# First graph layer in the edge sort: one chain of 64 batches, or two interleaved chains over turns of four steps

## The chip, the cores and the metric

The kernel runs on one core of one Trainium2 chip. The core has a tensor engine (PE), which multiplies matrices into PSUM, a vector engine (DVE), a scalar engine (ACT), GpSimd (POOL), which here computes almost nothing and issues indirect DMAs, and SyncE (SP), which issues plain DMAs. Each engine works through its own queue in order; semaphores order them against each other. The metric is device microseconds of one execution, the median of the runs.

## The reference, cut to what matters

The program is a chain of four graph layers, each followed by a feed-forward layer. `x` and `adj` hold 64 batches of 128 nodes with 128 features. What the change touches is the first graph layer and the sort of the edge list that the first feed-forward layer needs:

```python
# first graph layer, on a layer norm of x, 64 batches
neighbor_sum = jnp.einsum('bnm,bmd->bnd', adjacency, x)
agg = epsilon * x + neighbor_sum
h = jnp.einsum('bnd,dh->bnh', agg, W1) + b1          # 512 wide
h = jax.nn.silu(_rmsnorm(h, rms_weight))
out = jnp.einsum('bnh,hd->bnd', h, W2) + b2
...
# first feed-forward layer: 524288 edges drawn over 32768 numbers, 8192 nodes
e = jax.nn.leaky_relu(a_src[src] + a_dst[dst], negative_slope=0.2)
e_max = jax.ops.segment_max(e, dst, num_segments=M)
...
agg = jax.ops.segment_sum(msg, dst, num_segments=M)
```

Edges whose target is no node fall away; about a quarter stay. The kernel sorts those by target so that the segment sums become scans.

## The kernel before, in words

Each of the 128 partitions holds 4096 edges, and `count_edges` moves those that stay to the front. The fullest partition sets how many columns are worked on, in turns of `SORT_COLS` columns: its count, rounded up, is the register `used`. A step is 8 columns (`LANES`), a turn of before is 8 steps. `count_edges` goes once over all steps and counts the edges of each target in PSUM (L364); turns past `used` are jumped over one by one.

`sort_edges` goes over the same steps a second time. In each step DVE compares the targets' low and high parts with all digits (`one_hots`, L174 and L176: `hot_lo`, `hot_hi`). PE transposes the low part (`loT_ps`, L639) and adds to the counts (`count_ps`, L644). ACT copies both to SBUF (L616, L619). PE multiplies the transposes with themselves (`same_ps`, L652); DVE masks that to the earlier edges (`same`, L580) and takes the low half of the count (L585). PE adds up the places (`place_ps`, L660 to L664, 48 products). DVE picks out the edge's own place (`chosen`, L588), turns it into an address (L591 to L600), and POOL scatters the source numbers to DRAM, eight indirect DMAs a step (L678). Four buffers lie between DVE and POOL.

The graph layer of one batch is cut into eight parts `k`, one behind each step of a turn, on DVE, ACT and PE (`gnn_vector`, `gnn_scalar`, `gnn_tensor`): layer norm (`stats`, `mv`, `std`, `z`), aggregation and the 512-wide product with its bias (`small_ps`, `h_ps`), RMS norm (`hn`), Silu (`hs`), its transposes (`hsT_ps`) and copy (`hsT`), the second product (`small_ps`), the sum into `x_all`, the next layer norm (`z2`), and the row of the node table (`node`). So one batch runs in each turn. Turns past `used` run the eight parts without the sort, a batch each. The order of each engine is as written; no scheduler moves anything.

Behind the sort the table of nodes is stored, and the edge stage (from L742 on POOL) begins when all engines have reached the end of the block.

## Time and profile before

| | |
|---|---|
| median of 3 runs | 15859.75 us (15857.93 to 15864.9) |
| profiled execution | 15869.1 us, span 15867.3 us |
| busy share of the span | PE 62%, DVE 56%, ACT 36%, POOL 66% |
| sort, first scatter to last | 584.6 to 2118.5 us |
| layer alone behind it | to 2992 us |
| edge stage begins | 3003.6 us |

The shares are means over stages with different limits: how busy an engine is over the whole span says little of the sort. A row of the timeline gives the start, the length, the engine, the line, the operation with its output and inputs, and in brackets how long the engine idled before and what released it. A group of rows gives the count, then the busy time in us and the mean of one in ns. The granted clock of PE is told as a share of 2.4 GHz.

### The profile page before, as it was taken

Reading aid. Unit: us, or ns where it says so; the run is one execution under the profiler, and the core shown is the slowest. Engines: PE = TensorE matmul, PEld = TensorE weight load, DVE = VectorE, ACT = ScalarE, POOL = GpSimd, SP = SyncE. Lnnn points to the kernel's source line nnn. Section 1 sums busy time; section 2 is a strip of 40 time slices with the busy share of each in tenths; the row PEclk is TensorE's granted clock in tenths of the full one; section 3 lists DMA queues with packets and bytes.
Section 4 is the critical chain, followed back from the end, with each engine's and each line's share of the span. In section 5 each row is a group of like instructions: output and inputs, shape, how many; then the busy total and the mean of one; then the engine's idle time right before and its main releaser. Section 6 shows DMA issues by size and latency. Waiting matters only on the chain.

```text
span 15867.3 us, 234411 instructions
## 1 busy us (share of the span) xinstructions
PE 9889.8 (62%) x66927; PEld 8523.7 (54%) x66927; DVE 8872.6 (56%) x30652; ACT 5759.5 (36%) x15229; POOL 10475.2 (66%) x10677
## 2 busy tenths in 40 slices
PE   1455555300017777777777777777777777777775
PEld 0344432200005666666666666666666666666665
DVE  9766621233326656656656655665665665665663
ACT  0122222100004444444444444444444444444442
POOL 0477720377744777777777777777777777777777
PEclk9866655555557888888888888888888888888887
DMA  4000000122212333333333333333333333333333
GB/s 185 4 2 2 2 5 7 16 23 22 23 32 67 103 101 104 103 102 105 104 102 105 102 103 104 102 103 103 103 102 104 103 104 103 103 103 102 104 102 96
DMA packets 587411, 1256.28 MB, mean 79 GB/s; under 512 B 209272, under 2 KB 311163, under 8 KB 577406
## 3 DMA queue, kind: packets, MB, share of 16 engines
q0 software_dynamic: 470016, 1091.13, 25.5%
q1 hardware_dynamic: 106702, 138.83, 2.6%
q10 hardware_dynamic: 9648, 13.01, 0.2%
q8 instruction: 579, 9.49, 0.2%
q14 instruction: 466, 3.82, 0.1%
HBM read 1154.21 MB, written 88.05 MB: 78 GB/s over the span
## 4 chain that ended last, share of the span: by engine, by line
POOL 27%; PE 17%; issue 14%; DVE 8%; DMA 3%; ACT 1%; DVEq 0%; POOLq 0%; PEldq 0%; ACTq 0%
POOL ring L1325 27%; PE kT_ps L1484 5%; PE v_ps L1485 4%; DMA ring<-in_memory,index 3%; PE wide L1465 1%; PE wide L1349 1%; PE wide L1375 1%; DVE pair_sum L1890 1%; DVE pair_sum L1894 1%; DVE found L1896 1%; PE wide L1358 1%; DVE z L1710 0%; ACT std L1534 0%; PE wide L1341 0%; PE wide L1376 0%
## 5 line engine op out<-in xcount | busy, mean ns | idle before, releaser
L1325 POOL DMA_INDIRECT ring<-in_memory,index x8192 | 8083.7, 987 | 2716.9 <-issue 2493.5
L1484 PE MATMUL kT_ps<-diag,ring 128*128 128x128 f32 x16384 | 3737.7, 315 | 1144.0 <-DMA ring<-in_memory,index 1077.8
L1485 PE MATMUL v_ps<-ring,diag 128*128 128x128 f32 x16384 | 3651.4, 310 | 0.0
L1484 PEld LDWEIGHTS kT_ps<-diag,ring 128*128 128x128 f32 x16384 | 3002.9, 229 | 1170.0 <-issue 1015.9
L1485 PEld LDWEIGHTS v_ps<-ring,diag 128*128 128x128 f32 x16384 | 2971.5, 226 | 69.8 <-issue 69.8
L678 POOL DMA_INDIRECT sorted_src<-moved,place x1152 | 1182.3, 1026 | 927.9 <-DVE place L600 579.8
L1660 ACT ACTIVATE diag<-ident,mem_w 128x128 f32<-128x128 f32 x4096 | 1244.4, 386 | 0.0
L759 POOL DMA_INDIRECT rows<-node_table,index x1056 | 998.7, 946 | 341.8 <-issue 334.4
L1722 DVE SCALAR_TENSOR_TENSOR x<-wide,w_exp,x 128x128 f32<-128x128 f32 x512 | 179.1, 350 | 1681.2 <-PE wide L1341 1681.1
L821 PE MATMUL ends_ps<-ident,ends 128*32 128x128 f32 x3 | 0.8, 413 | 1405.4 <-DVEq L937 1405.4
L1918 DVE TENSOR_TENSOR diag<-ident,mem_w 128x1024 f32<-128x1024 f32 x512 | 629.1, 1229 | 241.8 <-PE v_ps L1485 205.8
L821 PEld LDWEIGHTS ends_ps<-ident,ends 128*32 128x32 f32 x3 | 0.3, 123 | 1405.5 <-DVEq L937 1405.4
L1546 ACT ACTIVATE hT<-wide,moe_b 128x128 f32<-128x128 f32 x1536 | 479.3, 363 | 731.4 <-PE wide L1349 727.9
L1672 ACT ACTIVATE qT_mem<-att_ps 128x128 f32<-128x128 f32 x512 | 141.9, 277 | 1516.9 <-DVE x_cur L1953 1457.2
L742 POOL IOTA bounds<- 128x128 f32 x1 | 0.2, 238 | 885.1 <-POOLq L125 885.1
L1358 PE MATMUL wide<-moe_w,hT 128*128 128x128 f32 x3072 | 498.6, 286 | 126.6 <-ACT hT L1546 125.0
L1349 PE MATMUL wide<-zT,moe_w 128*128 128x128 f32 x3072 | 557.4, 310 | 28.6 <-ACT zT L1538 0.7
L1546 ACT ACT_TABLE_LOAD x379 | 486.3, 1283 | 174.3 <-PE wide L1349 168.7
L660 PE MATMUL place_ps<-hot_hi,same 128*128 128x64 bf16 x1152 | 270.1, 235 | 425.5 <-DVE same L580 425.5
L1496 PE MATMUL att_ps<-kT,qT_mem 128*128 128x128 f32 x1024 | 263.0, 341 | 410.5 <-ACT v_mem L1676 410.5
L1534 ACT ACT_TABLE_LOAD x381 | 488.8, 1283 | 46.7 <-PEq L1159 40.0
L1358 PEld LDWEIGHTS wide<-moe_w,hT 128*128 128x128 f32 x3072 | 422.5, 199 | 147.2 <-ACT hT L1546 144.4
(487 smaller groups left out, 21860.7 us busy)
## 6 DMA issues: line engine op xcount, KB each, us to landing
ring<-in_memory,index POOLq DMA_INDIRECT x8192
running<-zero_row SPq DMA_DIRECT2D x48, 1024.0 KB, 26.3
routed<-in_route_wr SPq DMA_DIRECT2D x128, 257.0 KB, 3.8
sorted_src<-moved,place POOLq DMA_INDIRECT x1152, 2.1
rows<-node_table,index POOLq DMA_INDIRECT x1056, 2.9
segment_first<-zero_row SPq DMA_DIRECT2D x16, 1024.0 KB, 17.8
running<-state ACTq DMA_DIRECT2D x66, 192.0 KB, 2.1
adjT<-in_adjT SPq DMA_DIRECT2D x128, 64.0 KB, 1.9
```

The source lines that it names most:

```text
L660: pe.matmul(out, same[:, buf, l * P:(l + 1) * P], hot_hi[:, buf, h], start=True, stop=False)
L678: pool.indirect_dma_start(out=m["sorted_src"], out_offset=bass.IndirectOffsetOnAxis(ap=place[:, q, l:l + 1], axis=0), in_=moved[:, q, l:l ...
L759: pool.indirect_dma_start(out=rows[:, q, t, :], out_offset=None, in_=m["node_table"], in_offset=bass.IndirectOffsetOnAxis(ap=index[:, q, t ...
L1325: pool.indirect_dma_start(out=ring[:, (h % 2) * TOP + k, :], out_offset=None, in_=io["memory"], in_offset=bass.IndirectOffsetOnAxis(ap=ind ...
L1349: last = pe.matmul(wide[e % 2][:, half * D:(half + 1) * D], w1[:, e, half * D:(half + 1) * D], zT[:, :], start=True, stop=True)
L1358: pe.matmul(y, hT[:, p % 2, half * D:(half + 1) * D], w2[:, p, half, :], start=(half == 0), stop=False)
L1484: pe.matmul(kT_ps[:, 0:D], row[:, 0:D], d, start=(k == 0), stop=(k == TOP - 1))
L1485: last = pe.matmul(v_ps[:, 0:D], d, row[:, D:2 * D], start=(k == 0), stop=(k == TOP - 1))
L1534: act.activation(std[:, :], mv[:, 1:2], ACT.Sqrt, bias=eps_ln[:, :]).then_inc(S["std"], 1)
L1546: last = act.activation(hT[:, e % 2, half * D:(half + 1) * D], wide[e % 2][:, half * D:(half + 1) * D], ACT.Gelu, bias=b1[:, 2 * e + half: ...
L1660: last = act.activation(diag[:, 1, (k - HALF) * P:(k - HALF + 1) * P], ident[:, :], ACT.Copy, scale=mem_w[:, h * TOP + k:h * TOP + k + 1])
L1918: dve.tensor_tensor(diag[:, 0, :].rearrange("p (k t) -> p k t", k=HALF), ident[:, :].unsqueeze(1).to_broadcast([P, HALF, P]), w.unsqueeze( ...
```

## The change

The turn of the sort has four steps instead of eight (`SORT_COLS = 4 * LANES`), in `count_edges` too. Each turn now carries two batches (`CHAINS = 2`), with buffers of their own, and the layer is cut into 12 slots, three places in each step: on PE and DVE one behind the first product or comparison of a step, one before the places, one at the end; ACT has its three slots behind its second copy. Only 32 pairs are needed; turns from 32 on run the sort without the layer, in a nested loop that also jumps over turns past `used` in groups of 16. If fewer than 32 turns are used, the pairs left over run without the sort. The bias of the 512-wide product is no longer a product on PE: DVE adds it (`hb`), from a copy of the bias that lies on all partitions, and `hn` reads `hb`. The transposes of `hs` go back into `h_ps`, and those of the sort (`loT_ps`) into the upper half of `same_ps`. Each chain's loads of `x` and `adj` have their own semaphores, and the store of the node table no longer shares one.

```diff
-SORT_COLS = 8 * LANES
+SORT_COLS = 4 * LANES
+CHAINS = 2
+SLOTS = 12
...
-            with dve.Fori(0, STEPS // per) as i, dve.If(i < used):
+
+            def turn(i):
...
+            more_turns(dve, used, STEPS // per, turn)
...
-        loT_ps = ps("loT_ps", [P, LANES * P], BF16, c)
+        loT_ps = same_ps[:, LANES * P // 2:].bitcast(BF16)
...
-        TURNS, UN = STEPS // 8, 8
+        UN = SORT_COLS // LANES
+        TURNS, PAIRS = STEPS // UN, B // CHAINS
...
+            with eng.Fori(1, PAIRS) as i:
+                begin(i)
                 with eng.If(i < used):
-                    sort_turn(i)
+                    sort_turn(i, layer)
...
+                with eng.If(i >= used):
+                    for slot in range(SLOTS):
+                        layer(i, slot)
...
+            more_turns(eng, used, TURNS, sort_only, PAIRS)
...
+        def gnn_vector(dve, own, i, slot):
...
+            if slot == 0:
+                for ch in pair:
+                    dve.wait_ge(x_in[ch], 16 * (i + 1))
+                moments([t[:, :] for t in xa], stats, mv, s_var)
+            if slot == 1:
+                normalised([t[:, :] for t in xa], z, mv, s_var, std, s_std, rstd, s_z)
+            if slot == 4:
+                dve.wait_ge(s_h, done)
+                for ch in pair:
+                    dve.tensor_tensor(hb[ch][:, :], h_ps[ch][:, :], b1[:, :], ALU.add).then_inc(s_hb, 1)
+            if slot == 5:
+                dve.wait_ge(s_rms, done)
+                for ch in pair:
+                    own.do(dve.reciprocal(rstd_h[ch][:, :], std_h[ch][:, :]))
+                own.wait()
+                for ch in pair:
+                    dve.scalar_tensor_tensor(hn[ch][:, :], hb[ch][:, :], rstd_h[ch][:, :], rms_w[:, :],
+                                             ALU.mult, ALU.mult).then_inc(s_hn, 1)
+            if slot == 8:
+                dve.wait_ge(s_y, done)
+                for ch in pair:
+                    dve.tensor_tensor(x1[ch], xa[ch][:, :], small_ps[ch][:, D:2 * D], ALU.add).then_inc(s_x, 1)
+                dve.wait_ge(s_x, done)
+                moments(x1, stats2, mv2, s_var2)
+            if slot == 9:
+                normalised(x1, z2, mv2, s_var2, std2, s_std2, rstd2, s_z2)
+            if slot == 11:
+                dve.wait_ge(s_node, done)
+                for ch in pair:
+                    dve.tensor_copy(m["node"][:, bass.ds(CHAINS * i + ch, 1), :].rearrange("p o c -> p (o c)"),
+                                    small_ps[ch][:, 3 * D:3 * D + NCH]).then_inc(s_kept, 1)
+                dve.wait_ge(s_z2, done)
...
+        def gnn_scalar(act, i, slot):
...
+            if slot == 4:
+                for ch in pair:
+                    act.wait_ge(s_hb, CHAINS * i + ch + 1)
+                    act.activation(squares[ch][:, :], hb[ch][:, :], ACT.Square, accum_out=ssq[ch][:, :])\
+                        .then_inc(s_sq, 1)
+                act.wait_ge(s_sq, done)
+                for ch in pair:
+                    act.activation(std_h[ch][:, :], ssq[ch][:, :], ACT.Sqrt, bias=eps_rms[:, :], scale=1.0 / (4 * D))\
+                        .then_inc(s_rms, 1)
+            if slot == 5:
+                for ch in pair:
+                    act.wait_ge(s_hn, CHAINS * i + ch + 1)
+                    act.activation(hs[ch][:, :], hn[ch][:, :], ACT.Silu).then_inc(s_hs, 1)
+            if slot == 6:
+                for ch in pair:
+                    act.wait_ge(s_hsT, CHAINS * i + ch + 1)
+                    act.activation(hsT[ch][:, :], h_ps[ch][:, :], ACT.Copy).then_inc(s_hsTs, 1)
...
+        def gnn_tensor(pe, i, slot):
...
+            if slot == 3:
+                for ch in pair:
+                    pe.wait_ge(s_aggT, CHAINS * i + ch + 1)
+                    pe.matmul(h_ps[ch][:, :], aggT[ch][:, :], w1[:, :], start=True, stop=True).then_inc(s_h, 1)
+            if slot == 6:
+                for ch in pair:
+                    pe.wait_ge(s_hs, CHAINS * i + ch + 1)
+                    for q in range(4):
+                        cols = slice(q * D, (q + 1) * D)
+                        last = pe.transpose(h_ps[ch][:, cols], hs[ch][:, cols], m["ident"][:, :])
+                    last.then_inc(s_hsT, 1)
+            if slot == 7:
+                for ch in pair:
+                    pe.wait_ge(s_hsTs, CHAINS * i + ch + 1)
+                    out = small_ps[ch][:, D:2 * D]
+                    for q in range(4):
+                        pe.matmul(out, hsT[ch][:, q * D:(q + 1) * D], w2[:, q, :], start=(q == 0), stop=False)
+                    pe.matmul(out, m["ones"][0:1, :], b2[:, :], start=False, stop=True).then_inc(s_y, 1)
...
                     last.then_inc(counted, 1)
+                    if layer:
+                        layer(i, 3 * k)
                     pe.wait_ge(loT_ready, g + 1)
...
                     last.then_inc(same_made, 1)
+                    if layer:
+                        layer(i, 3 * k + 1)
                     wait(pe, chosen_done, g)
...
                     last.then_inc(placed, 1)
-                    gnn_tensor(pe, i, k)
+                    if layer:
+                        layer(i, 3 * k + 2)
```

What follows are rows of the engines' queues, each with its line in the kernel that it belongs to. First PE between the places of one step and those of the next, where the 512-wide product of the layer stands. Before, one batch (the product behind the places, ahead of the next step's transposes):

```order
L533 MATMUL small_ps<-adjT,z 128x128
L534 MATMUL small_ps<-eps_ident,z 128x128
L536 MATMUL h_ps<-gnn_w,aggT 128x512
L537 MATMUL h_ps<-gnn_b,ones 128x512
L636 REGISTER_ALU
L639 MATMUL loT_ps<-identb,hot_lo 128x128 x8
L644 MATMUL count_ps<-hot_hi,hot_lo 128x64 x8
L652 MATMUL same_ps<-hot_loT 128x128 x8
L660 MATMUL place_ps<-hot_hi,same 128x64
```

Now, with `same_ps` also the target of the transposes, and `_0` and `_1` the two chains:

```order
L603 MATMUL small_ps<-adjT_0,z_0 128x128
L604 MATMUL small_ps<-eps_ident,z_0 128x128
L600 REGISTER_ALU
L603 MATMUL small_ps<-adjT_1,z_1 128x128
L604 MATMUL small_ps<-eps_ident,z_1 128x128
L722 REGISTER_ALU
L725 MATMUL same_ps<-identb,hot_lo 128x128 x8
L730 MATMUL count_ps<-hot_hi,hot_lo 128x64 x8
L608 MATMUL h_ps<-gnn_w,aggT_0 128x512
L608 MATMUL h_ps<-gnn_w,aggT_1 128x512
L740 MATMUL same_ps<-hot_loT 128x128 x8
L750 MATMUL place_ps<-hot_hi,same 128x64
```

The two products into `h_ps` have moved from behind the places to between `count_ps` and the second `same_ps`, and the bias product is gone. Next PE one step later, around the second product of the layer. Before, it stood behind the places:

```order
L662 MATMUL place_ps<-count_parts,hot_loT 128x64 x2
L664 MATMUL place_ps<-base_parts,hot_loT 128x64 x3
L546 MATMUL small_ps<-gnn_w,hsT 128x128 x4
L547 MATMUL small_ps<-gnn_b,ones 128x128
L636 REGISTER_ALU
L639 MATMUL loT_ps<-identb,hot_lo 128x128 x8
L644 MATMUL count_ps<-hot_hi,hot_lo 128x64 x8
```

Now:

```order
L725 MATMUL same_ps<-identb,hot_lo 128x128 x8
L730 MATMUL count_ps<-hot_hi,hot_lo 128x64 x8
L614 MATMUL h_ps<-ident,hs_0 128x128 x4
L614 MATMUL h_ps<-ident,hs_1 128x128 x4
L740 MATMUL same_ps<-hot_loT 128x128 x8
L621 MATMUL small_ps<-gnn_w,hsT_0 128x128 x4
L622 MATMUL small_ps<-gnn_b,ones 128x128
L621 MATMUL small_ps<-gnn_w,hsT_1 128x128 x4
L622 MATMUL small_ps<-gnn_b,ones 128x128
L750 MATMUL place_ps<-hot_hi,same 128x64
```

The transposes of `hs` stand ahead of the second `same_ps`, and the eight products and two bias products into `small_ps` ahead of the places. Last ACT, from the norm of `h` to the copy of the transposes of `hs` (`ssq` is the sum of squares, `hot_loT` the sort's copy). Before:

```order
L514 ACTIVATE std<-ssq,eps_rms 128x1
L616 ACTIVATE hot_loT<-loT_ps 128x1024
L618 REGISTER_ALU
L619 ACTIVATE count_parts<-count_ps 128x512
L518 ACT_TABLE_LOAD
L518 ACTIVATE hs<-hn 128x512
L616 ACTIVATE hot_loT<-loT_ps 128x1024
L618 REGISTER_ALU
L619 ACTIVATE count_parts<-count_ps 128x512
L521 ACTIVATE hsT<-hsT_ps 128x512
```

Now:

```order
L574 ACTIVATE squares,ssq_1<-hb_1 128x512
L578 ACTIVATE std_h_0<-ssq_0,eps_rms 128x1
L578 ACTIVATE std_h_1<-ssq_1,eps_rms 128x1
L583 ACT_TABLE_LOAD
L583 ACTIVATE hs_0<-hn_0 128x512
L583 ACTIVATE hs_1<-hn_1 128x512
L700 ACTIVATE hot_loT<-same_ps 128x1024
L702 REGISTER_ALU
L703 ACTIVATE count_parts<-count_ps 128x512
L587 ACTIVATE hsT_0<-h_ps 128x512
L587 ACTIVATE hsT_1<-h_ps 128x512
```

Both Silu, which wait for `hn` of the same turn, stand ahead of the next step's copy `hot_loT`, as the one Silu did, and the norm now stands in the same step as they.

## Rows read from the trace of the kernel before

**Rows 1.** Windows: stretch, length, busy (count) per engine, clock, DMA, GB/s.
```profile
584.60:2118.50 1533.90, 802.46 (x10779) 699.10 (x10779) 949.61 (x2096) 326.28 (x506) 1182.28 (x1152) 0.64 0.03 2
2118.50:2992.00 873.50, 452.67 (x1102) 246.41 (x1102) 147.83 (x529) 260.38 (x484) 0.04 (x1) 0.50 0.02 6
4900.00:15800.00 10900.00, 8348.18 (x52985) 7350.90 (x52985) 6551.41 (x24094) 5017.03 (x13863) 8063.35 (x8216) 0.84 0.36 103
```

**Rows 2.** Page, instruction view of line 678, and waits of the sort.
```profile
L678 POOL DMA_INDIRECT sorted_src<-moved,place x1152 | 1182.3, 1026 | 927.9 <-DVE place L600 579.8
...
L678 POOL DMA_INDIRECT sorted_src<-moved,place x1152: 971/972/2003, 584.6 to 2117.6; - x192
...
DVE moved L599 <- DMA sorted_src<-moved,place: 115.0, 90, 2.4
```

**Rows 3.** Timeline of DVE: start, length, line, operation [idle before, releaser].
```profile
1213.45 0.69 DVE L588 TENSOR_TENSOR chosen<-place_ps,hot_hi 128x512 f32<-128x512 f32 x1 [2.31 <-PE place_ps L664]
...
1218.26 1.21 DVE L580 TENSOR_TENSOR same<-same_ps,before 128x1024 bf16<-128x1024 f32 x1
...
1222.37 0.69 DVE L588 TENSOR_TENSOR chosen<-place_ps,hot_hi 128x512 f32<-128x512 f32 x1 [2.31 <-PE place_ps L664]
...
1227.67 1.23 DVE L174 TENSOR_TENSOR hot_lo<-dst_lo,digits 128x1024 bf16<-128x1024 bf16 x1 [0.79 <-issue]
...
1285.12 0.69 DVE L588 TENSOR_TENSOR chosen<-place_ps,hot_hi 128x512 f32<-128x512 f32 x1 [1.81 <-PE place_ps L664]
```

**Rows 4.** Timeline at the end of the sort stage.
```profile
2991.95 0.39 SPq L443 DMA_DIRECT2D node_table<-node  x1
...
3003.62 0.24 POOL L742 IOTA bounds<- 128x128 f32 x1 [885.08 <-POOLq L125]
```

**Rows 5.** Groups of DVE instructions, alone stretch and sort.
```profile
L480 DVE TENSOR_SCALAR z<-xa,mv,rstd 128x128 f32<-128x128 f32 x42 | 14.5, 346 | 1.5
...
L585 DVE TENSOR_TENSOR count_parts<-count_ps,count_parts 128x512 bf16<-128x512 f32 x144 | 97.7, 678 | 0.0
```

**Rows 6.** Timeline of PE, one batch alone.
```profile
2122.00 0.79 PE L533 MATMUL small_ps<-adjT,z 128*128 128x128 f32 x2 [2.94 <-DVE z L480]
2122.59 0.63 PE L534 MATMUL small_ps<-eps_ident,z 128*128 128x128 f32 x2
...
2123.59 2.07 PE L536 MATMUL h_ps<-gnn_w,aggT 128*128 128x512 f32 x2 [0.37 <-ACT aggT L509]
...
2132.51 2.07 PE L546 MATMUL small_ps<-gnn_w,hsT 128*128 128x128 f32 x8 [0.69 <-ACT hsT L521]
...
2134.51 0.79 PE L547 MATMUL small_ps<-gnn_b,ones 1*128 1x128 f32 x2
```

**Rows 7.** Timeline of PE in the sort, two steps.
```profile
1214.49 1.03 PE L639 MATMUL loT_ps<-identb,hot_lo 128*128 128x128 bf16 x8
...
1216.63 1.04 PE L652 MATMUL same_ps<-hot_loT 128*128 128x128 bf16 x8 [0.69 <-ACT hot_loT L616]
...
1246.61 1.12 PE L536 MATMUL h_ps<-gnn_w,aggT 128*128 128x512 f32 x2 [0.37 <-ACT aggT L509]
...
1248.71 0.62 PE L639 MATMUL loT_ps<-identb,hot_lo 128*128 128x128 bf16 x8
...
1250.45 0.62 PE L652 MATMUL same_ps<-hot_loT 128*128 128x128 bf16 x8 [0.88 <-ACT hot_loT L616]
```

**Rows 8.** Timeline of ACT.
```profile
1215.55 1.02 ACT L616 ACTIVATE hot_loT<-loT_ps 128x1024 bf16<-128x1024 bf16 x1 [1.56 <-PE loT_ps L639]
...
2130.02 0.63 ACT L518 ACTIVATE hs<-hn 128x512 f32<-128x512 f32 x1
```

**Rows 9.** Count stage: instructions of line 364, and the DVE row behind.
```profile
L364 PE MATMUL counts_ps<-hot_hi,hot_lo x1152: 232/241/242, 271.0 to 519.8; 128*128 128x64 bf16 x192
...
549.23 0.69 DVE L321 COPY lane_count<-counts_ps 128x512 f32<-128x512 f32 x1 [29.82 <-issue]
```

**Rows 10.** DMA issues: operation, count, size, us to landing.
```profile
node_table<-node SPq DMA_DIRECT2D x1, 768.0 KB, 8.7
```

More of the change, by code:

```diff
@@ L77, in link, with turn @@
         self.wait()
+    def turn(self, first, i, each):
+        self.base, self.n = first + i * each, 0
     def enter(self, i, each):
@@ L359, in _, with turn @@
             per = SORT_COLS // LANES
-            with pe.Fori(0, STEPS // per) as i, pe.If(i < used):
+            def turn(i):
                 for k in range(per):
@@ L456, in turns_with_layer, with end @@
+            def end(which=chains):
+                for own, links in which:
+                    assert own.n == links, f"a turn signals {own.n} times, not {links}"
+            begin(0)
+            sort_turn(0, layer)
+            end()
+            with eng.Fori(1, PAIRS) as i:
+                begin(i)
                 with eng.If(i < used):
[L457 removed]
+                    sort_turn(i, layer)
                     eng.nop(nofuse=True)
[L459 to L465 removed]
```

245 lines of the change are left out of this document (116 added, 129 removed).

## The prediction

> **What bounds the kernel now.** I read the slices of the span first, to find the stages; then the windows of the two stages that the change touches; then, inside the first, who waits for whom; then the timelines of VectorE (DVE) and TensorE (PE) step by step. The edge sort runs from 584.6 to 2118.5 us, and the graph layer's left-over batches run alone from there to 2992 us [rows 1]. Alone, DVE ran 529 instructions, 12 to a batch, so 44 batches in 873.5 us: 19.85 us each, one after the other, with PE busy 52% and DVE 17% [rows 1]. In this stage a chain of waits is the bound, and no engine is.
>
> In the sort POOL is the bound. Its 1152 scatters start 1.332 us apart (584.6 to 2117.6 over 1151 intervals), 10.66 us for a step of eight, and DVE waited 90 times for a scatter to free its buffer, 115 us in all [rows 2]. So 18 turns of 8 steps ran, and DVE, unheld, would have needed (1533.9 − 115)/144 = 9.85 us a step. A step without layer work takes 8.92 us on the chain, from `chosen` to the next `chosen` [rows 3]: 4.8 us on DVE to `same`, 1.2 us for it, then 2.9 us in which PE makes `place_ps`; 2.31 us of that DVE idles.
>
> **How often each thing now runs.** Counted from the seeded input, the fullest partition keeps 1094 edges: 18 turns of 64 columns, or 35 turns of 32, so 140 steps instead of 144. As 35 is over 32, all 32 pairs fall inside the sort; the alone branch never runs. The 873.5 us go, and the question is what a turn of four steps with two batches takes. Call it T. For POOL alone it is 4 × 10.66 = 42.6 us.
>
> **A layered turn on DVE's chain.** Four bare steps are 4 × 8.92 = 35.7 us with PE at its lower clock (the granted clock was 0.50 in the alone stage, which is 1.2 GHz). Where PE ran nearer its upper level the wait for `place_ps` was 1.81 us, 0.5 less [rows 3]: 33.7 us.
>
> DVE's layer work: 147.8 us over 44 batches is 3.36 us a batch [rows 1], 6.7 a pair. Slot 1's share (two reciprocals and two `z` of 0.35 us [rows 5], about 1.0) sits in the 2.31 us wait for `place_ps` and costs nothing. The new bias add on DVE (`hb`, two of 128×512 from PSUM, like L585's 0.68 us [rows 5], 1.4) sits in the same wait in the next step. If that cover went, they would cost 2.4. The rest, 5.7, lies on the chain. The end of a turn stalls DVE 0.79 us [rows 3], now once per four steps. Together 6.5.
>
> Three waits are new, all because the layer's PE work stands between parts of a step on PE's one queue.
> (a) Step 1: two `h` products stand between `count_ps` and the `same_ps` product. Zero is the end of `place_ps`. PE then runs two aggregations (2122.00 to 2123.22, 1.22 each), the transposes (0.82 to their successor), the count (0.64), two `h` of 2.0, and `same_ps` at 1.04 [rows 6, 7]: 8.9 us, against DVE's 4.8: 4.1 late. At the upper clock the aggregations are about 0.8 each, the transposes and count 0.9 together, `h` 1.05 and `same_ps` 0.62 [rows 7]: 5.2, 0.4 late.
> (b) Step 2: on ACT the two Silu stand ahead of the copy of the one-hot transposes, and they wait for DVE's `hn`. After the second `hn`: Silu 0.63, copy 1.02 [rows 8], `same_ps` 1.04 or 0.62, against DVE's two comparisons at 1.75: 0.9 or 0.6 late.
> (c) Step 2: the `y` products of both batches (2.0 + 0.6 us each [rows 6]) stand before `place_ps`. They wait for ACT's first copy of `hsT`, 1.15 us behind the one-hot copy, and end at 1.15 + 5.2 = 6.4; `place_ps` could otherwise start at 2.4 (`same_ps`, then DVE's `same`). About 4.2 late at the lower clock. Scaled by `h` (1.12 against 2.07 [rows 6, 7]) a `y` is 1.5, and it is 2.1 late.
> The other layer products (aggregation, `z2` transposes, node) come behind `place_ps` or before it while PE idles for DVE, and I cost them at nothing outside (a): PE's cover there is the 4 us in which DVE makes the next one-hots and `same`; uncovered they would be some 4 us a turn. The two activation-table loads of a turn stay two, now for two batches; each is issued right behind the last use of the old table and ends while ACT waits for DVE. The loads of `x` and `adjT` on SyncE wait for the turn before and have two steps to land: nothing.
>
> T is then 35.7 + 6.5 + 4.1 + 0.9 + 4.2 = 51.4 at the lower clock throughout, and 33.7 + 6.5 + 0.4 + 0.6 + 2.1 = 43.3 at the upper. Which is nearer? Mean clocks were 0.64 where PE was busy 52%, in the sort, and 0.84 where it was 77%, in the last stages [rows 1]. A sort step needs PE some 4.4 us (802.5 less 18 batches of about 9, over 144) and a pair some 13 (16.5 at the lower clock, as below, some 9 at the upper), so about 31 of 47 us, 65%: by the line between those two rows 0.74, half the time at each level. I take T = 47.4, above POOL's 42.6: DVE's chain becomes the bound and POOL waits.
>
> The Trainium skill speaks against the change here: SBUF — State Buffer, section "Who interferes with whom", says that a VectorE instruction with two SBUF inputs contends with a GpSimd instruction that reads SBUF, and the new `hn` reads two where the old one read PSUM. The scatters do stretch: median 0.972, mean 1.026, longest 2.003 us [rows 2], 62 us over the sort beside 290 two-input comparisons, 0.2 us for each. Two more of them a turn are 0.4 us on an engine that would idle 4.8 us a turn: the sum stays.
>
> **The sum.** The profiled execution took 15869.1 us (span 15867.3), 9.35 over the median of the runs, and its edge stage began at 3003.6 [rows 4]; the 12865.5 us behind that I leave as they are. Now the new start of that stage.
> - Count stage: four steps fewer at (519.8 − 271.0)/143 = 1.74 us, 7 less. After it DVE idled 29.8 us, which is 46 skipped turns at 0.63 [rows 9]; the nested loop skips 13 inner and 5 outer: 18 less. One first slot, 1 more. First scatter at 584.6 − 24 = 561.
> - 32 layered turns of 47.4: 1517.
> - 12 steps without layer at POOL's 10.66: 128.
> - Behind the last scatter: 18 skips of 0.63 on POOL, hidden so far, 11.3. The close took 11.64 us from the store of `node_table` [rows 4], of which 8.7 was its landing [rows 10]; that store now lands early: 2.9. I take 14; the bounds are 3 and 23.
>
> 561 + 1517 + 128 + 14 = 2220, 784 us before 3003.6. 15869.1 − 784 − 9.35 is 15,076 us. Each us of T is worth 32.
>
> **The rivals.**
> POOL stays the bound (T = 42.6): for it speak the 115 us that it held DVE; against it, that even the upper-clock sum is 43.3, and it counts no time for a semaphore to cross engines. 14,922 us. 0.08.
> PE's layer work is hardly hidden: all of it on the chain is 2 × (10.3 − 2.07) = 16.5 us a pair (452.7 us over 44 [rows 1], without the bias product that goes [L537 has the form of L536 in rows 6]), T = 35.7 + 6.5 + 16.5 = 58.7, 15,437 us. The three PE stalls make up half of that already; against it, agg and node lie where DVE is busy. Between 51.4 and 58.7: 0.14.
> The chain does not overlap: every slot waits for the one before it, in queues where the sort's next instruction stands behind. Price 2 × 19.85 on top of 35.7 and 0.8, T = 76.2 and 15,998 us, slower. It decides from T = (3003.6 − 561 − 128 − 14)/32 = 71.9. Against it: in the sort of before the layer cost (9.85 − 8.92) × 8 = 7.4 us a batch, not 19.85. 0.02.
> Scatters stretched throughout: each at 2.003 and the usual 0.306 to the next (1.332 − 1.026) makes 18.5 us a step and T = 73.9, 15,924 us. The rows show 5% of it. 0.01. (The Trainium skill's rule above, at its strongest, would be this.)
> That the layer would not run inside the sort would need under 32 turns; the count says 35.
>
> **How the numbers follow.** The forecast, T between 43.3 and 51.4, has 0.75 and reaches from 14,945 to 15,204 us. The range takes in a part of the PE rival and the tail's bounds: 14,940 to 15,230. A measurement of this kernel can tell 0.2%, 32 us, from no change: only the last two rivals come near, so faster 0.97, same 0.01, slower 0.02.
>
> **What would show it.** Right: no stretch in which the layer runs alone; the edge stage starting near 2220; turns of 47 us in the scatters' starts, with POOL waiting for `place`; DVE's wait for `same_ps` in step 1 and for `place_ps` in step 2 each 2 to 4 us above the usual; last three turns at 42.6. Wrong: turns at 42.6 with DVE held by scatters, turns over 52 us, or a mean clock in the sort under 0.6 or over 0.9.

## The result and the profile after

The changed kernel takes 14,978.0 us (median of 4 runs, 14,966.6 to 14,996.6), the kernel before 15,862.3 beside it: ratio 0.9443, 95% interval 0.9431 to 0.9454, 884 us less. The prediction was 15,076, in a range of 14,940 to 15,230. The profiled run of the changed kernel took 14,970.4 us; its span is 14,968.6.

The stage in which the layer ran alone is gone: behind the last scatter of the sort nothing is left but the close. GpSimd's timeline shows the first scatter, the last, and the first instruction of the edge stage.

```profile
558.08 1.32 POOL L770 DMA_INDIRECT sorted_src<-moved,place  x1 [549.80 <-DVE place L682]
...
2095.55 0.97 POOL L770 DMA_INDIRECT sorted_src<-moved,place  x1 [0.30 <-issue]
2106.02 0.24 POOL L834 IOTA bounds<- 128x128 f32 x1 [9.50 <-POOLq L131]
```

The edge stage starts at 2106.0 us, 897.6 earlier than before [rows 4]. From there to the end the kernel takes 12,862.6 us, and 12,863.7 before; all that changed lies ahead of it. The start was forecast as 2220, the sum of four terms. (A layered turn carries two batches of the layer, a bare step carries none; the close is what stands between the end of the last scatter and the edge stage. The 12 bare steps are measured as what is left of the 2106.0 behind the other three terms.)

| term | forecast, us | measured, us |
|---|---|---|
| first scatter | 561 | 558.1 |
| 32 layered turns of T | 32 x 47.4 = 1517 | 32 x 44.14 = 1412.6 |
| 12 bare steps | 128 | 125.8 |
| behind the last scatter | 14 | 9.5 |

So 104 of the 114 us of the miss are in T. (The profiled run of before lay 9.35 us above its median, and the forecast took that off; that of after lay 7.7 below its own. These 17 us account for the difference to the miss of the time, 98.) T is read off VectorE's timeline: the first and the last row here are the first `same` of turn 0 and of turn 31, and (1919.94 - 551.48)/31 is 44.14. Between them stand step 2's wait of the turn before (3.41 us) and the waits of one turn, from step 0 to the start of the next.

```profile
551.48 1.22 DVE L660 TENSOR_TENSOR same<-same_ps,before 128x1024 bf16<-128x1024 f32 x1 [2.27 <-PE same_ps L740]
...
1192.27 0.69 DVE L670 TENSOR_TENSOR chosen<-place_ps,hot_hi 128x512 f32<-128x512 f32 x1 [3.41 <-PE place_ps L754]
...
1214.48 0.69 DVE L670 TENSOR_TENSOR chosen<-place_ps,hot_hi 128x512 f32<-128x512 f32 x1 [1.54 <-PE place_ps L754]
...
1219.54 1.22 DVE L660 TENSOR_TENSOR same<-same_ps,before 128x1024 bf16<-128x1024 f32 x1
...
1221.27 1.28 DVE L537 TENSOR_TENSOR hb<-h_ps,gnn_b 128x512 f32<-128x512 f32 x2
1222.50 0.69 DVE L670 TENSOR_TENSOR chosen<-place_ps,hot_hi 128x512 f32<-128x512 f32 x1
...
1230.22 1.23 DVE L660 TENSOR_TENSOR same<-same_ps,before 128x1024 bf16<-128x1024 f32 x1 [1.18 <-PE same_ps L740]
...
1237.48 0.69 DVE L670 TENSOR_TENSOR chosen<-place_ps,hot_hi 128x512 f32<-128x512 f32 x1 [5.44 <-PE place_ps L754]
...
1240.70 0.48 DVE L549 TENSOR_TENSOR x_all<-xa,small_ps 128x128 f32 x2 [0.17 <-DVE place L682]
...
1248.80 0.69 DVE L670 TENSOR_TENSOR chosen<-place_ps,hot_hi 128x512 f32<-128x512 f32 x1 [2.31 <-PE place_ps L754]
...
1253.03 1.22 DVE L180 TENSOR_TENSOR hot_lo<-dst_lo,digits 128x1024 bf16<-128x1024 bf16 x1 [0.85 <-issue]
...
1919.94 1.19 DVE L660 TENSOR_TENSOR same<-same_ps,before 128x1024 bf16<-128x1024 f32 x1
```

`chosen` waits for `place_ps`, `same` for `same_ps`, in brackets. Step 1 (1219.54 to 1222.50) waits for nothing: `hb` ends just as `place_ps` does. Step 2 has the long wait, 5.44 us behind `y` (the layer's second product). Over the 32 layered turns the means are, with the middle between the two clock levels of the forecast beside them:

| step | `same_ps`, forecast | measured | `place_ps`, forecast | measured |
|---|---|---|---|---|
| 0 | 0 | 0.07 | 1.06 | 1.50 |
| 1 | 2.25 | 0.01 | 0.66 | 0.06 |
| 2 | 0.75 | 1.18 | 5.21 | 4.34 |
| 3 | 0 | 0.00 | 2.06 | 2.31 |

All waits together are 9.5 us of a turn (forecast 12.0); the rest, VectorE's own work with its end of turn, is 34.7 (forecast 35.4).

PE's timeline shows why step 1 does not wait and step 2 does; the windows below it have the granted clock.

```profile
1216.75 1.96 PE L608 MATMUL h_ps<-gnn_w,aggT 128*128 128x512 f32 x4
...
1218.55 0.61 PE L740 MATMUL same_ps<-hot_loT 128*128 128x128 bf16 x8
...
1227.36 1.97 PE L614 MATMUL h_ps<-ident,hs 128*128 128x128 f32 x8 [4.22 <-ACT hs L583]
...
1229.98 2.02 PE L621 MATMUL small_ps<-gnn_w,hsT 128*128 128x128 f32 x8
...
1234.65 0.79 PE L622 MATMUL small_ps<-gnn_b,ones 1*128 1x128 f32 x2
```

```profile
558.10:2096.50 1538.40, 904.69 (x11447) 804.13 (x11444) 1076.77 (x2631) 474.53 (x912) 1164.04 (x1120) 0.68 0.04 6
...
1215.00:1220.00 5.00, 4.16 (x35) 2.91 (x33) 4.43 (x12) 1.96 (x4) 3.95 (x4) 0.90 0.11 27
1220.00:1225.00 5.00, 2.24 (x64) 2.15 (x64) 4.83 (x10) 2.97 (x7) 3.88 (x4) 1.00 0.02 0
1230.00:1235.00 5.00, 5.00 (x21) 4.33 (x20) 1.82 (x2) 1.63 (x2) 3.78 (x5) 0.50 0.02 0
```

The columns are as in [rows 1]. The two `h` (four rows of the trace) and the `same_ps` behind them take 2.4 us: at 1215 to 1225 the clock was 0.90 to 1.00, the upper level (2.4 GHz). The two `y` with their bias rows, 1229.98 to 1235.44, run at 0.50, the lower one (1.2 GHz), and only then come the place products. The mean clock of the sort is 0.68, under the 0.74 of the forecast.

Over the 32 layered turns `h` is always as here (clock 1.00 in 31 of them, 0.96 in one), and `y` is not: in 14 turns its clock is 0.50 throughout, and step 2 then waits 5.57 us for `place_ps`; in the other 18 it is 0.66 to 0.98, and the wait is 3.39. The turns take 45.3 and 43.2 us accordingly, mostly one after the other.

On ScalarE the copy of the one-hot transposes is queued behind the two Silu, as foreseen:

```profile
1226.68 1.30 ACT L583 ACTIVATE hs<-hn 128x512 f32<-128x512 f32 x2 [1.55 <-DVE hn L544]
1227.88 1.01 ACT L700 ACTIVATE hot_loT<-same_ps 128x1024 bf16<-128x1024 bf16 x1
```

GpSimd's scatters, answering to [rows 2]:

```profile
L770 POOL DMA_INDIRECT sorted_src<-moved,place x1120 | 1164.1, 1039 | 924.2 <-DVE place L682 592.0 <-issue 332.1
```

Of the 592.0 us, 549.8 lie ahead of the first scatter, so GpSimd idled 42 us in the whole sort, and VectorE, which had waited 115 us for scatters [rows 2], now waits for none. GpSimd's own pace is (1164.1 + 332.1)/35 = 42.75 us a turn against the chain's 44.14: two engines 3% apart.

### The profile page after: what moved, and what is told of

Its sections match the earlier page's. It is cut to its first block, busy times and chain, and to the rows that moved or that the text cites. A ratio compares the mean times of both kernels' runs of the same rounds, so it can differ in the third digit from the quotient of the medians.

```text
span 14968.6 us, 232582 instructions
## 1 busy us (share of the span) xinstructions
PE 9545.5 (64%) x66479; PEld 8378.3 (56%) x66479; DVE 8865.5 (59%) x30656; ACT 5649.0 (38%) x15157; POOL 10474.6 (70%) x10645
## 4 chain that ended last, share of the span: by engine, by line
POOL 21%; PE 21%; issue 14%; DVE 13%; DMA 3%; ACT 2%; DVEq 0%; POOLq 0%; PEldq 0%; ACTq 0%
POOL ring L1417 21%; PE kT_ps L1576 6%; PE v_ps L1577 5%; DMA ring<-in_memory,index 3%; PE wide L1557 2%; PE wide L1441 1%; DVE pair_sum L1986 1%; DVE pair_sum L1982 1%; DVE found L1988 1%; PE wide L1450 1%; DVE vals_i L1947 1%; DVE z L1802 1%; PE wide L1467 1%; DVE rest L1946 1%; ACT std L1626 1%
## 5 line engine op out<-in xcount | busy, mean ns | idle before, releaser
L770 POOL DMA_INDIRECT sorted_src<-moved,place x1120 | 1164.1, 1039 | 924.2 <-DVE place L682 592.0
L1746 ACT ACTIVATE e_mem<-masked,m_mem 128x128 f32<-128x128 f32 x512 | 205.5, 401 | 904.0 <-DVE m_mem L2030 894.6
L1441 PEld LDWEIGHTS wide<-zT,moe_w 128*128 128x128 f32 x3072 | 463.8, 217 | 67.8 <-issue 64.2
```

The costliest lines, as they stand in the source:

```text
L770: pool.indirect_dma_start(out=m["sorted_src"], out_offset=bass.IndirectOffsetOnAxis(ap=place[:, q, l:l + 1], axis=0), in_=moved[:, q, l:l ...
L1441: last = pe.matmul(wide[e % 2][:, half * D:(half + 1) * D], w1[:, e, half * D:(half + 1) * D], zT[:, :], start=True, stop=True)
```

## The experiments

The theory to test: VectorE's chain with its PE waits sets T, and GpSimd's own pace is 1.4 us a turn shorter. All times of "the edge stage" are starts of its first instruction on GpSimd, the IOTA above; T is always the mean of 31 intervals of step 0's `same` on VectorE, which runs ahead of GpSimd by the four buffers.

**Half of the scatters.** The waits for the scatters count four a step instead of eight.

```diff
-                    for l in range(LANES):
+                    for l in range(LANES // 2):
                         pool.indirect_dma_start(
```

> Leaves out half of the edges' places: GpSimd issues 4 scatters a step instead of 8, so the sorted list is half filled. In the changed kernel GpSimd is idle for only 42 us of the sort, and VectorE never waits for a scatter: two engines within 3% of each other. Theory A (VectorE's chain with its waits for PE sets the turn, GpSimd follows): the layered turn stays at 43.4 to 44.2 us, only the 12 bare steps behind it fall from 10.5 to the 8.9 us of the chain, and the edge stage starts at 2106 - 12 x 1.6 = 2087 us. Theory B (GpSimd's 42.8 us a turn is what holds the turn up, the chain only takes up the slack): the turn falls to 41.5 us or less and the edge stage starts before 2020 us.

GpSimd's timeline, last scatter and first instruction of the edge stage:

```profile
2075.94 0.97 POOL L770 DMA_INDIRECT sorted_src<-moved,place  x1 [0.30 <-issue]
2091.01 0.24 POOL L834 IOTA bounds<- 128x128 f32 x1 [14.10 <-POOLq L131]
```

T 44.19; the edge stage at 2091.0, with 14.1 us of close instead of 9.5; the 12 bare steps (2076.9 - 557.9 - 32 x 44.19)/12 = 8.7 us each. With GpSimd half empty, a layered turn is no shorter, and Theory A holds. But two shifts cancel in that sum. Step 2's wait for `place_ps` grew from 4.34 to 5.25 us, as `y` ran at 0.50 in 30 of the 32 turns (14 in the changed kernel); all else in a turn took 0.9 us less, nearly all of it in VectorE's instructions of 8 columns (`moved` 171 ns instead of 222, `place` 158 instead of 193, in the layered turns). What lengthens these in the changed kernel is not shown; it is not the number of scatters alone, as before the change, with all of them, `moved` took 171 too.

**y behind the place products.**

```diff
-                    if layer:
+                    if layer and k != 2:
                         layer(i, 3 * k + 1)
                     wait(pe, chosen_done, g)
...
                     last.then_inc(placed, 1)
+                    if layer and k == 2:
+                        layer(i, 3 * k + 1)
                     if layer:
                         layer(i, 3 * k + 2)
```

> The ten matmuls of the pair's second product y are issued behind the place matmuls of step 2 instead of ahead of them. Theory (term (c) of the sum: in step 2 VectorE's wait for place_ps is 4.34 us on the mean, against 2.31 us in the step without them, because y stands ahead on PE): that wait falls to about 2.3 us, the turn to GpSimd's 42.8 us, the run gets 25 to 42 us faster than the changed kernel (ratio to the kernel before near 0.942). Rival (the wait only moves): VectorE then waits 0.7 us (y at the upper clock) to 2.6 us (lower) for y before x1, the turn stays at 43.5 us or more and the run within 15 us of the changed kernel.

VectorE's groups over the sort, first of the changed kernel, then of this one (busy, mean ns, idle ahead and its releaser):

```profile
L660 DVE TENSOR_TENSOR same<-same_ps,before 128x1024 bf16<-128x1024 f32 x139 | 168.9, 1215 | 38.1 <-PE same_ps L740 37.9
...
L670 DVE TENSOR_TENSOR chosen<-place_ps,hot_hi 128x512 f32<-128x512 f32 x139 | 96.1, 692 | 290.4 <-PE place_ps L754 289.9
...
L681 DVE COPY moved<-src 128x8 int32 x136 | 29.9, 220 | 21.1 <-DVE place_f L678 7.6
...
L549 DVE TENSOR_TENSOR x_all<-xa,small_ps 128x128 f32 x62 | 15.0, 284 | 5.2 <-DVE place L682 5.2
```

```profile
L670 DVE TENSOR_TENSOR chosen<-place_ps,hot_hi 128x512 f32<-128x512 f32 x139 | 96.1, 691 | 206.6 <-PE place_ps L754 206.6
...
L681 DVE COPY moved<-src 128x8 int32 x136 | 34.8, 256 | 43.5 <-DMA sorted_src<-moved,place 25.0 <-DVE place_f L678 7.1
...
L549 DVE TENSOR_TENSOR x_all<-xa,small_ps 128x128 f32 x62 | 15.0, 283 | 32.9 <-PE small_ps L622 30.7 <-DVE place L682 2.2
```

And GpSimd's group in this kernel:

```profile
L772 POOL DMA_INDIRECT sorted_src<-moved,place x1120 | 1180.4, 1054 | 892.7 <-DVE place L682 558.5 <-issue 334.2
```

The wait for `place_ps` in step 2 fell from 4.34 to 1.80 us; 1.0 of it came back as the wait of x1 (`x_all` in the rows) for y: 30.7 us over the 31 turns of the 62 instructions. The first ten turns take 39.6 to 41.5 us, but T is 42.83 and the edge stage starts at 2090.9, 15 us earlier. The run takes 14,967.4 us (14,945.8 to 14,972.8), ratio 0.9428 [0.9415, 0.9441]: 11 less than the changed kernel, within the spread of either, where the theory had 25 to 42. VectorE now waits for scatters again (25.0 us), because GpSimd has become the bound, and its scatters grew from 1039 to 1054 ns: (1180.4 + 334.2)/35 = 43.3 us a turn. The expectation had taken GpSimd's pace as fixed.

The same with half of the scatters left out:

> The kernel with y behind the place matmuls, with half of the scatters left out (half of the edges' places are not stored). With all scatters its turns were 41.0 us at first and 42.8 on the mean. Theory (its chain alone is 41.0 us, and GpSimd is now what binds): all turns 40.5 to 41.3 us, 12 bare steps of 8.9. Rival (the later turns were long for another reason, the clock of PE or x1's wait for y): turns go on between 41 and 45.5 us.

GpSimd's timeline at the edge stage:

```profile
1988.29 0.24 POOL L836 IOTA bounds<- 128x128 f32 x1 [14.11 <-POOLq L131]
```

T 41.0 (40.2 to 42.4), no long turns later on, the edge stage at 1988.3. So the chain alone is 41.0 us with y behind, and 44.2 with y ahead in the first run: 3.2 us for term (c), with y ahead at the lower clock in nearly all turns. With all scatters the same move takes T from 44.14 to 42.83, 1.3 us.

**Dummy matmuls ahead of the wait for `hs`.**

```diff
             if slot == 6:
+                for n in range(FILL):
+                    pe.matmul(small_ps[0][:, 3 * D + 32:3 * D + 96], hot_loT[:, 1, 0:P], hot_loT[:, 1, 0:64],
+                              start=True, stop=True)
                 for ch in pair:
```

> Forty bf16 matmuls (64 columns each, result not used) are added on PE just ahead of its wait for hs in step 2, where PE is idle for 4.2 us. Theory (the lower clock behind that idle time is what makes y 5.4 us long): the granted clock in the 5 us behind it rises from 0.50 to near 1.0, y takes under 3.5 us, the wait for place_ps in step 2 falls by 1 to 2 us, the turn to GpSimd's 42.8 us and the run by 25 to 42 us against the changed kernel. Rival (the clock there is not set by this gap): granted clock as before, the run the same within 15 us, or slower if the forty delay the transposes of hs.

PE's timeline and the windows of this kernel in the same turn (columns as above):

```profile
1228.29 2.27 PE L612 MATMUL small_ps<-hot_loT 128*128 128x64 bf16 x40
1232.06 1.32 PE L618 MATMUL h_ps<-ident,hs 128*128 128x128 f32 x8 [1.49 <-ACT hs L584]
```

```profile
1230.00:1235.00 5.00, 3.21 (x30) 2.34 (x28) 4.01 (x9) 3.59 (x6) 4.09 (x4) 0.84 0.02 0
1235.00:1240.00 5.00, 5.00 (x20) 4.16 (x19) 1.43 (x2) 1.32 (x2) 3.78 (x5) 0.50 0.02 0
```

In this turn the transposes of `hs` lie in the first of these windows and y in the second. The transposes ran faster (359 ns on the mean of all turns, 427 without the dummies; they reached the upper level in 15 of 32 turns), y did not (392 ns a matmul, 387 without; at 0.50 in 16 turns, 14 without). T 44.29, 14,990.4 us, ratio 0.9449 [0.9436, 0.9462]: the same. The forty took only 2.3 us, so PE still idled 1.5 to 3.1 us ahead of the transposes, where it had idled 3.4 to 4.2. That shortening this idle time raises the clock of y is refuted; closing it was not tried, and what sets the clock of y is open.

**The bias product back on PE.**

```diff
-pe.matmul(h_ps[ch][:, :], aggT[ch][:, :], w1[:, :], start=True, stop=True).then_inc(s_h, 1)
+pe.matmul(h_ps[ch][:, :], aggT[ch][:, :], w1[:, :], start=True, stop=False)
+pe.matmul(h_ps[ch][:, :], m["ones"][0:1, :], b1[0:1, :], start=False, stop=True).then_inc(s_h, 1)
...
-dve.tensor_tensor(hb[ch][:, :], h_ps[ch][:, :], b1[:, :], ALU.add).then_inc(s_hb, 1)
+dve.tensor_copy(hb[ch][:, :], h_ps[ch][:, :]).then_inc(s_hb, 1)
```

> The bias product of h goes back to PE as one matmul of one row and 512 columns for each chain behind h, and VectorE only copies h. Theory (PE has slack in step 1: there VectorE's waits for same_ps, h and place_ps are 0.0 to 0.1 us on the mean, so term (a) of the sum is hidden): the turn grows by 0 to 1.5 us, of which GpSimd's floor shows little, run 0 to 50 us slower than the changed kernel. Rival (PE has none: the two bias products of 2.1 us at the upper clock, 4.0 at the lower, lengthen the turn in full): turn 46.2 to 48.1 us, run 66 to 128 us slower.

VectorE's groups over the sort, to set beside those of the changed kernel above:

```profile
L661 DVE TENSOR_TENSOR same<-same_ps,before 128x1024 bf16<-128x1024 f32 x136 | 165.4, 1216 | 87.0 <-PE same_ps L741 86.7
...
L671 DVE TENSOR_TENSOR chosen<-place_ps,hot_hi 128x512 f32<-128x512 f32 x136 | 94.0, 692 | 301.9 <-PE place_ps L755 301.9
```

T 46.35: 13 of 31 turns take 42.9 to 44.2 us, and 18, those in which y ran at 0.50, take 47.7 to 48.5. Step 1 now waits 1.53 us for `same_ps` and 0.62 for `place_ps`, where the changed kernel had 0.01 and 0.06, and the step ahead of its `same` grew from 9.11 to 10.76 us. The run (one only) took 15,049.5, 71 us more. The wait for `same_ps` is there in both kinds of turn (1.4 and 1.6 us), and step 2 takes as long as in the changed kernel (13.3 us), so the added time is that of step 1. The rival was right: PE had no slack there, the two products of the changed kernel just fitted. Moving the bias to VectorE, where it lies in a wait, is worth 2.2 us a turn.

**No layer beside the sort.** All turns but the first run the sort alone.

```diff
-                    sort_turn(i, layer)
+                    sort_turn(i, None)
...
-                with eng.If(i >= used):
-                    for slot in range(SLOTS):
-                        layer(i, slot)
```

> Leaves the first graph layer out of all turns but the first (62 of 64 batches are not computed). What is left is the sort alone, without a stage behind or beside it. Theory (GpSimd's own pace is the floor of the sort, the layer now costs only what lies above it): turns of 42.4 to 42.9 us from GpSimd, edge stage about 558 + 35 x 42.65 + 10 = 2060 us, so the whole 64 batches cost 45 us of the changed kernel's 14,978. Rival (the layer's VectorE work stretches the scatters): the scatter's mean falls from 1.039 to under 1.0 us, and the sort ends before 2020 us.

GpSimd's group in this kernel:

```profile
L768 POOL DMA_INDIRECT sorted_src<-moved,place x1120 | 1126.2, 1006 | 896.4 <-DVE place L680 556.7 <-issue 339.7
```

The edge stage starts at 2040.4, between the two. (1126.2 + 339.7)/35 = 41.9 us a turn: GpSimd is the floor, as in theory, but the floor itself is lower without the layer, because a scatter takes 1006 ns instead of 1039 (38 us over 1120). The first scatter is 5.4 us late here (two memsets). So the 62 batches left out here cost 66 to 71 us in the changed kernel, 1.1 a batch, against 19.85 alone.

**One chain instead of two.**

```diff
-CHAINS = 2
+CHAINS = 1
```

> One chain instead of two: every turn carries one batch, 35 of the 64 batches run beside the sort and 29 alone behind it. Theory (what the change bought is the alone stage, and one chain leaves VectorE slack below GpSimd's pace): turns of 42.0 to 42.8 us, 29 alone batches of 19.85 us (the length that one had before), edge stage near 558 + 35 x 42.5 + 29 x 19.85 + 10 = 2630 us, run 525 us slower than the changed kernel, near 15,500. Rival (a turn's cost comes from spreading the chain over 12 places, not from the second batch): turns of 44 us as in the changed kernel, edge stage near 2685 us.

GpSimd's timeline, last scatter and edge stage:

```profile
2067.70 0.97 POOL L770 DMA_INDIRECT sorted_src<-moved,place  x1 [0.30 <-issue]
2583.64 0.24 POOL L834 IOTA bounds<- 128x128 f32 x1 [514.96 <-POOLq L131]
```

T is 42.24, bound by GpSimd, for whose scatters VectorE waits 63 us in all; then come 505 us (514.96 less the close of 9.5) for 29 batches, 17.4 us each; 15,427.0 us in the one run, 449 more than with two chains. The theory was right and a batch alone cheaper than thought. By T the second chain costs 1.9 us a turn; by the last scatter, 2067.7 against 2095.5, it costs 28 us in the whole sort, as GpSimd's pace is 43.1 us a turn here ((1168.4 + 340.2)/35).

**What stretches the scatters.** In 1200 us of the changed kernel's sort (700 to 1900), 868 scatters took 63.6 us over the 0.97 of an undisturbed one. I sorted them by what VectorE did in their first 0.97 us (some lie beside two instructions and count twice): 104 of 163 beside the first one-hot were over 0.1 us longer, 70 of 71 beside the second; 8 of 52 beside `hn`; none of 187 beside `same`, which reads as many elements, one operand from PSUM. The instruction that was under way when the scatter started sorts them more sharply. Two scatters on GpSimd, each under the first one-hot on VectorE:

```profile
1217.79 1.23 DVE L180 TENSOR_TENSOR hot_lo<-dst_lo,digits 128x1024 bf16<-128x1024 bf16 x1 [0.17 <-DVE place L682]
1217.93 1.94 POOL L770 DMA_INDIRECT sorted_src<-moved,place  x1 [0.30 <-DVE place L682]
...
1227.22 1.22 DVE L180 TENSOR_TENSOR hot_lo<-dst_lo,digits 128x1024 bf16<-128x1024 bf16 x1
1227.83 1.46 POOL L770 DMA_INDIRECT sorted_src<-moved,place  x1 [0.30 <-issue]
```

Of the 99 scatters that started under the first one-hot, 97 ended 0.84 to 0.85 us behind the end of that one-hot, early starters (1.94 us long) and late ones (1.05 us) alike; the other two started in its last 0.06 us and were held by the second one-hot. The 8 long ones beside `hn` ended 0.84 to 0.85 us behind the end of `hn`. The second one-hot, which follows the first at once, held the 97 no longer. So these scatters are not slowed at a rate: their end goes by the end of the one VectorE instruction that was under way when they started. For the experiment the digits that both one-hots compare with were put into PSUM (a bank was freed by letting the chains share one):

```diff
-    dig = m["digits"]
+    dig = m.get("digits_ps", m["digits"])
...
+            own.link(dve.tensor_copy(digits_ps[:, :], m["digits"][:, :]))
```

> The row of digits that both one-hots of VectorE (128x1024 and 128x512) compare with is read from PSUM instead of SBUF; to free a PSUM bank the two chains' small products share one, so ScalarE and PE wait for both chains' z2T. In the changed kernel 104 of 163 scatters beside the 128x1024 one-hot and 70 of 71 beside the 128x512 are over 0.1 us longer than 0.97, and hardly any beside operations that read PSUM. Theory A (it is the second SBUF operand of VectorE that holds GpSimd up): the scatter's mean falls from 1.039 to 0.97 to 0.99 us; the run changes by little, 0 to 15 us faster, because VectorE's chain of 44.1 us sets the turn. Theory B (it is the one-hots' bf16 writes, or that they are issued while GpSimd writes its descriptors): mean stays at 1.03 to 1.05.

GpSimd's group in this kernel, and under it VectorE's first one-hot:

```profile
L774 POOL DMA_INDIRECT sorted_src<-moved,place x1120 | 1103.4, 985 | 960.4 <-DVE place L686 615.1 <-issue 345.3
```

```profile
L180 DVE TENSOR_TENSOR hot_lo<-dst_lo,digits_ps 128x1024 bf16<-128x1024 f32 x131 | 159.8, 1220 | 33.4 <-issue 27.2 <-DVE place L686 0.9
```

The scatter's mean fell to 985 ns, with VectorE's 128x1024 at the same length (1220 ns, 1223 before). Beside the two one-hots nothing is stretched any more (under 0.005 us on the mean); beside `hn`, which still reads two operands from SBUF, 26 of 28 are, by 0.36 us. The copy in PSUM is f32 where the digits in SBUF are bf16, so the edit changed the type too; but beside `hn`, whose two SBUF operands are f32, scatters are still stretched, so an f32 operand as such does not take the stretch away. Theory A holds. This is the rule of the Trainium skill, SBUF — State Buffer, section "Who interferes with whom", that the prediction weighed; the trace agrees, and its weight lay on the eight comparisons of a turn and not on the two `hn`. T fell to 43.49 (the wait for `place_ps` in step 2 was 3.86 us instead of 4.34), and the edge stage started at 2081.5, 24.5 us earlier; but the run took 15,000.2 us (14,986.3 to 15,007.4), ratio 0.946 [0.9447, 0.9473], 22 more than the changed kernel, outside what was expected: from the edge stage on it took 12,903 us, 40 more, in code that nothing had touched.

Both edits together:

> Both edits together: digits read from PSUM, and y behind the place matmuls of step 2. Theory A: scatters of 0.97 to 0.99 us make GpSimd's turn 32 x (0.98 + 0.303) = 41.1 us, VectorE's chain is 41.0: the edge stage starts near 2010 us, the run is 70 to 95 us faster than the changed kernel, near 14,890. Theory B: as with y alone, GpSimd at 43 us a turn, the run within 20 us of the changed kernel.

GpSimd's timeline, last scatter and edge stage:

```profile
1995.33 0.97 POOL L776 DMA_INDIRECT sorted_src<-moved,place  x1 [0.30 <-issue]
2005.80 0.24 POOL L840 IOTA bounds<- 128x128 f32 x1 [9.50 <-POOLq L131]
```

T 41.06, the edge stage at 2005.8, 14,909.8 us (14,892.5 to 14,921.7), ratio 0.9399 [0.9386, 0.9411]: 68 us under the changed kernel, where the edge stage is 100 us earlier. Again the later layers take more, 12,914 us.

**The 40 us behind the sort.** Two kernels ask where they come from: the shared bank with the digits read from SBUF, and the changed kernel with one useless copy.

```diff
+        spare = sb("spare", [P, P], F32, c)
...
+            own.link(dve.tensor_copy(spare[:, :], m["digits"][:, :]))
```

> The shared PSUM bank and ScalarE's and PE's joint waits for z2T as in the kernel that reads digits from PSUM, but digits read from SBUF again. Theory (only where digits is read from changes the scatters): scatter mean 1.03 to 1.05 us, turn 43.8 to 44.5, edge stage 2100 to 2110 us as in the changed kernel. Rival (the shared bank or the joint waits made the scatters short): mean under 1.0. What the later layers take from the edge stage on (12,863 us in the changed kernel, 12,903 with digits in PSUM) shows whether the other PSUM layout lengthens them: then 12,900 here, otherwise 12,860 to 12,880.

> The changed kernel with one VectorE copy more (digits into an unused SBUF tile) ahead of the sort; all else as it was. Theory (the 40 us by which the later layers were longer with digits in PSUM come from where the program lies, not from PSUM): from the edge stage on about 12,900 us, edge stage at 2106. Rival (they come from the PSUM layout): 12,860 to 12,880 us, the run within 10 us of the changed kernel.

The shared bank: scatters of 1044 ns, T 44.0, the edge stage at 2101.9, 12,901.9 us behind it, 15,008.8 in all (ratio 0.9464 [0.9448, 0.948]). So bank and joint waits did not shorten the scatters. The copy: the edge stage at 2099.0, 12,901.7 us behind it, 15,001.2 in all (0.9458 [0.9442, 0.9474]). So one more instruction of VectorE ahead of the sort, with nothing else changed, went with the longer time. In the last of the runs the copy of digits took the place of an empty instruction of VectorE, so that its program is as long as the changed kernel's (53,981 records of VectorE in both traces, 53,982 in those with one more):

```diff
-            dve.nop(nofuse=True).then_inc(parts_ready, 1)
+            dve.tensor_copy(digits_ps[:, :], m["digits"][:, :]).then_inc(parts_ready, 1)
+            dve.wait_ge(parts_ready, 1)
```

> The kernel with digits in PSUM and y behind the place matmuls; the copy of digits takes the place of an empty instruction of VectorE ahead of the sort, so that VectorE's program is not one instruction longer than the changed kernel's (one more made the later layers 39 us longer, with nothing else changed). Theory (the place of VectorE's later code is what costs those 40 us): edge stage at 2006 us as before, from there 12,860 to 12,885, the run near 14,880. Rival (PSUM layout or PE's order): from the edge stage on 12,900 to 12,915, the run near 14,910 as without it.

GpSimd's timeline, last scatter and edge stage:

```profile
1993.73 0.97 POOL L776 DMA_INDIRECT sorted_src<-moved,place  x1 [0.30 <-issue]
2004.20 0.24 POOL L840 IOTA bounds<- 128x128 f32 x1 [9.50 <-POOLq L131]
```

14,853.0 us (14,841.4 to 14,867.4), ratio 0.9367 [0.9354, 0.9379]; the edge stage at 2004.2, and 12,845.9 us behind it, less than the 12,860 to 12,885 expected. This version beats the changed kernel by 125 us. That the instruction makes the difference rests on the groups, not on one pair: the times behind the sort are of one profiled execution each, and the runs of the changed kernel alone spread over 30 us. Four kernels with the instruction took 12,902 to 12,914 us there and five without it 12,846 to 12,880; all five runs of this version are shorter than all five of the same edits with the instruction (14,892.5 to 14,921.7), while those of the changed kernel and of the one with the useless copy overlap. Where the 40 us lie can be seen in one group of the later layers, 5000 to 14,000 us: of the changed kernel, of the one with the useless copy, and of this last one.

```profile
L2010 DVE TENSOR_TENSOR diag<-ident,mem_w 128x1024 f32<-128x1024 f32 x421 | 517.4, 1229 | 41.7 <-DVE vals_i L1949 9.5 <-DVE mem_w L2020 6.6
```

```profile
L2012 DVE TENSOR_TENSOR diag<-ident,mem_w 128x1024 f32<-128x1024 f32 x420 | 516.3, 1229 | 75.3 <-PE v_ps L1579 45.1
```

```profile
L2016 DVE TENSOR_TENSOR diag<-ident,mem_w 128x1024 f32<-128x1024 f32 x422 | 517.9, 1227 | 41.5 <-DVE vals_i L1955 9.2 <-DVE mem_w L2026 5.8 <-PE v_ps L1583 0.2
```

`diag` is idle 41.7, 75.3 and 41.5 us, and the 45.1 that are new are put down to PE's `v_ps`. How one instruction brings that about is open. The edit changed where the later code of VectorE lies, but no trace here shows a mechanism.

## Why the prediction was right, and where it was off

The direction and the size were right, and so was the mechanism, an alone stage that goes and a turn set by VectorE's chain with its waits for PE. The term that was mis-sized is T, by 3.3 us of 47.4, of which (a) is 2.2 and (c) 1.1; the other differences cancel. T came out near the low end of its range (43.3 to 51.4). By its steps:

- **The alone stage goes, and nothing of it comes back.** Right: no stretch of it is left [rows 1], and 35 turns hold all 32 pairs.
- **First scatter, bare steps, tail**: 561, 128 and 14 were 558.1, 125.8 and 9.5.
- **DVE's layer work on the chain, z and `hb` in the wait for `place_ps`.** Right: all of VectorE's own time is 34.7 us a turn against 35.4. The end of a turn is 0.85 here, 0.79 before [rows 3].
- **(a) Step 1, `same` behind two `h`**: 0.4 to 4.1, and half way was taken. It is 0.01: this term alone is 2.2 of the 3.3 us. The clock was taken as one mean of the whole sort, and laid over every term alike; where PE works from the aggregations on into `h` and `same_ps` it was 0.90 to 1.00. At `h` it was 0.96 to 1.00 in all 32 turns. The upper-clock sum of (a), "0.4 late", was the right one. That the fit is exact, and not loose, is shown by the bias run.
- **(b) Step 2, behind Silu**: 0.6 to 0.9, measured 1.18.
- **(c) Step 2, behind y**: 2.1 to 4.2, and 3.15 was taken. The wait is 4.34, 2.0 over step 3's: 3.3 over it in the 14 turns with y at the lower clock, 1.1 in the others. So the mechanism was right and the term about 1 us too large at either clock. The half-scatter pair's 3.2 us agrees with the figure at the lower clock.
- **DVE's chain becomes the bound and POOL waits.** Right, shown by half the scatters; but by 1.4 us a turn (44.14 against 42.75), not 4.8. The rival that POOL stays the bound was nearer than its 0.08: any 1.4 us off the chain makes it true, as the run with y behind shows.
- **Scatter stretch.** The forecast gave 0.4 us a turn to the two `hn` and left the sum as it was. The mean went from 1026 to 1039 ns, 0.4 us over 32 scatters; beside the sort alone it is 1006. For T it did not matter, for what can still be gained it does.
- **The mean clock** was 0.68, not 0.74, and T was shorter all the same: of the two terms tied to it, (a) ran at the upper level, and (c) at the lower in 14 turns and between the two in 18. The forecast's line from busy share to clock went through two rows of [rows 1] and left out the third: in the alone stretch PE was busy 52% as in the sort, at 0.50 and not 0.64.

## What to carry to other kernels

A chain that is slow by its waits costs next to nothing once its pieces stand in the waits of another loop (here 1.1 us a batch instead of 19.85); what is left of its cost is read step by step, as what each piece adds in front of the one instruction that the loop's bound engine waits for, with the clock of that very step and not a mean of the stage. Where two engines are within a few per cent of each other, a saving on one shows only until the other binds, and the second one's pace must itself be asked for: here it hung on VectorE's second SBUF operand. Compare kernels stage by stage, since code that nobody touched took 40 us more or less from one kernel to the next.

## What the hardware showed that was not expected

- With one VectorE instruction more ahead of the sort the later layers took 39 us more (12,862.6 to 12,901.7; 12,902 to 12,914 in four kernels); with none more they took 12,846 to 12,880 (five kernels with all edges in place and the same length of VectorE's program). One profiled execution each; the mechanism is open.
- A scatter of 0.97 us that starts under a VectorE instruction with two SBUF operands ends 0.84 to 0.85 us behind that instruction's end (97 of 99 under the first one-hot of the changed kernel: up to 0.97 us more), or after its own 0.97 us where that is later (under `hn`); with one operand in PSUM it takes 0.00 more, and VectorE itself is no slower (1220 ns for 1223).
- Forty matmuls that cut PE's idle time ahead of the transposes from 3.9 to 2.45 us on the mean raised the clock of these (427 to 359 ns), not that of the ten matmuls of y after them (0.50 in 16 turns of 32, 14 without).
